# Triangle attention on three blocks of 64 keys, with both rows of a pair read in one operation

**Trace summary.** One profiled execution on the slowest core, in us unless ns is written; L12 is line 12 of the kernel. 1 busy time (PEld: TensorE's weight loads), 2 busy tenths in 40 slices (PEclk: granted clock), 3 DMA queues, 4 the chain that ended last, 5 costly groups with the idle time before them and its releaser, 6 DMA issues.

```text
span 647.6 us, 34834 instructions
## 1 busy us (share of the span) xinstructions
PE 602.3 (93%) x14162; PEld 419.6 (65%) x14162; DVE 528.2 (82%) x799; ACT 510.4 (79%) x1026; POOL 398.0 (61%) x347
## 2 busy tenths in 40 slices
PE   5768499989999999999999999999999999999994
PEld 4543276656767677767677767677776777676763
DVE  4777368868888888888888888888888888888895
ACT  4659487867888888888888888888888888888882
POOL 5728146655666666666666666666666666666663
PEclk9978699989999999999999999999999999999998
DMA  9900112222222222222222222222222222222211
GB/s 271 321 20 3 44 33 58 70 52 75 65 64 66 73 73 69 64 67 67 73 73 71 58 65 73 73 72 66 64 66 73 73 70 64 67 67 73 73 52 42
DMA packets 56835, 47.94 MB, mean 74 GB/s; under 512 B 7200, under 2 KB 56800, under 8 KB 56800
## 3 DMA queue, kind: packets, MB, share of 16 engines
q1 hardware_dynamic: 56800, 47.48, 27.3%
HBM read 19.14 MB, written 9.44 MB: 44 GB/s over the span
## 4 chain that ended last, share of the span: by engine, by line
PE 82%; SPq 4%; DMA 4%; DVE 4%; issue 3%; ACT 3%; POOL 0%; DVEq 0%; ACTq 0%; POOLq 0%
PE ps L875 19%; PE ps L835 19%; PE ps L861 13%; PE ps L883 11%; PE ps L899 8%; PE ps L852 6%; PE ps L844 5%; DMA x_dup<-x_all 3%; SPq L291 2%; DVE x_all L601 1%; ACT x_sq L441 1%; DMA x_all<-in_x 1%; SPq L292 1%; PE ps L733 1%; ACT x_all L400 1%
## 5 line engine op out<-in xcount | busy, mean ns | idle before, releaser
L369 POOL TENSOR_TENSOR prob<-prob,ebias 128x768 f32<-128x768 f32 x192 | 271.3, 1413 | 210.5 <-ACT prob L486 210.5
L672 DVE RECIPROCAL rec<-den 128x192 f32<-128x192 f32 x192 | 257.4, 1342 | 0.1
L653 DVE SCALAR_TENSOR_TENSOR prob<-ps,mask_f,bias 128x768 f32<-128x768 f32 x192 | 153.8, 801 | 21.3 <-PE ps L835 19.9
L835 PE MATMUL ps<-qk 32*64 32x192 f32 (+1 forms) x3072 | 148.0, 350 | 1.1 <-DVE prob L653 1.1
L492 ACT ACTIVATE prob<-prob 128x768 f32<-128x768 f32 x192 | 133.9, 698 | 10.6 <-DVE prob L653 4.7
L486 ACT ACTIVATE prob<-ps 128x768 f32<-128x768 f32 x192 | 126.4, 658 | 1.7 <-PE ps L835 1.0
L835 PEld LDWEIGHTS ps<-qk 32*64 32x64 f32 (+1 forms) x3072 | 85.6, 158 | 43.3 <-issue 30.2
L665 DVE SCALAR_TENSOR_TENSOR den<-e_gate,ps 128x192 f32<-128x192 f32 x192 | 61.9, 352 | 56.1 <-PE ps L883 56.0
L861 PE MATMUL ps<-x_dup,w_qk 64*128 64x384 f32 x384 | 90.3, 547 | 12.6 <-DMA x_dup<-x_all 5.9
L875 PE MATMUL ps<-prob,v_keys 128*32 128x192 f32 x1536 | 100.2, 331 | 0.9 <-ACT v_keys L472 0.9
L362 POOL TENSOR_TENSOR o_gated<-o_sb,rec 128x384 f32<-128x384 f32 x96 | 96.6, 1007 | 5.4 <-DVE rec L672 5.4
(11 more groups left out here) (107 smaller groups left out, 564.0 us busy)
## 6 DMA issues: line engine op xcount, KB each, us to landing
x_dup<-x_all SPq DMA_DIRECT2D x192, 96.0 KB, 2.1
x_all<-in_x SPq DMA_DIRECT2D x12, 768.0 KB, 7.0
x_nat<-in_x SPq DMA_DIRECT2D x96, 96.0 KB, 1.9
out<-o_out SPq DMA_DIRECT2D x96, 96.0 KB, 1.7
wv_in<-in_L_conv_w_v SPq DMA_DIRECT2D x2, 32.0 KB, 5.9
wg_in<-in_L_conv_w_g SPq DMA_DIRECT2D x2, 32.0 KB, 6.0
wq_sb<-in_L_conv_w_q SPq DMA_DIRECT2D x1, 32.0 KB, 6.3
wk_sb<-in_L_conv_w_k SPq DMA_DIRECT2D x1, 32.0 KB, 5.4
```

The lines of the kernel that those rows point to most:

```text
L369: pool.tensor_tensor(tile, tile, table, ALU.mult).then_inc(p_high, 1)
L653: dve.scalar_tensor_tensor(out=probs_of(par, heads, part), in0=scored(heads, part), scalar=mask_f[:, part:part + 1], in1=table, op0=ALU.mu ...
L672: dve.reciprocal(rec[:, par, r, :], den[:, r, :]).then_inc(rec_ok, 1)
L835: last = pe.matmul(dst, qk[rows, par, 1, r, keys], qk[rows, par, 0, r, :], start=True, stop=True, tile_position=(E * h, at))
```

**Old kernel.**

| what | value |
|---|---|
| device time, median of 3 | 646.84 us (646.24 to 648.14) |
| device time of the profiled execution | 649.44 us |
| span in the profile | 647.6 us |
| PE busy | 602.3 us, 93% of the span, 14162 matmuls |
| DVE busy | 528.2 us, 82% |
| ACT busy | 510.4 us, 79% |
| POOL busy | 398.0 us, 61% |
| granted TensorE clock, 200 to 600 us | 1.00 |
| PE share of the chain that ended last | 82% |
| DVE residual, L680, 128x192 | mean 357 ns |
| ACT value copy, L472, 128x256, two a pair | mean 382 ns |
| ACT output copy, L463 and L465, 128x192, one each a pair | mean 331 ns |

**Task.**

```python
def _L0_conv_ref(pairwise_repr, mask, w_q, w_k, w_v, w_g, b_g, w_b, w_o):
    B, N, D, H, DH = (1, 192, 64, 4, 32)
    scale = DH ** (-0.5)
    x = pairwise_repr
    bias = einsum('bijd,dh->bhij', x, w_b)
    q, k, v = (einsum('brnd,dhe->brhne', x, w.reshape(D, H, DH)) for w in (w_q, w_k, w_v))
    scores = einsum('brhie,brhje->brhij', q, k) * scale + bias[:, None]
    scores = where(mask[:, None, None, None, :], scores, -1e9)
    attn = softmax(scores, axis=-1)
    o = einsum('brhij,brhje->brhie', attn, v)
    o = o.transpose(0, 1, 3, 2, 4).reshape(b, n, n, h * dh)
    gates = sigmoid(x @ w_g + b_g)
    return o * gates @ w_o
# x is (1, 192, 192, 64) f32; the result is x + _L0_conv_ref(group_norm(x, 32 groups), ...)
```

**Modification.** The loop's keys are three blocks of 64. A block of both rows stands on the 128 partitions, 64 for each row, in scores, probabilities, bias tables and values. TensorE uses tiles of 64x32 for the query/key, gate, value and attention products, 32x64 for the scores, and 128x32 for the output product. PSUM is laid out anew: scores take banks 0 to 5, query/key shares banks 2 and 3 with them, gates and values banks 4 and 5, and the output product moves to banks 6 and 7 beside outputs and sums. The outputs of both rows are copied in one operation, likewise their denominators and the values. The bias addition of the branch that runs is a plain addition without the mask factor. The order of every engine's step changes, the x_dup copy runs four pairs ahead, and ahead of the loop VectorE, not ScalarE, writes `bias_rows`, each block twice. In the diff below, removed lines are shown where an operation stays and its form changes; of the other functions only the new lines stand, and the old ones are in the listing above.

```diff
+        SIX_BANKS = ((2, 0, 1), (3, 4, 5))
         qk_ps = bank[:, QK_BANK:QK_BANK + 2, 0:UW]
+        gate_ps = bank[:, GV_BANK:GV_BANK + 2, 0:N]
+        v_ps = bank[:, GV_BANK:GV_BANK + 2, N:N + HE + HE // 2]
         o_ps = [bank[:, O_BANK + r, 0:N] for r in range(2)]
         sum_ps = [bank[:, O_BANK + r, N:2 * N] for r in range(2)]
-        gate_ps = bank[:, O_BANK:O_BANK + 2, 0:N]
-        v_ps = bank[:, O_BANK:O_BANK + 2, N:N + 2 * HE]
+        both_o = bank[:, O_BANK:O_BANK + 2, 0:N]
+        both_sums = bank[:, O_BANK:O_BANK + 2, N:2 * N]
         OUT_AT = UW
         HALF_OUT = PAIR // 2
-        out_ps = bank[:, 2:4, OUT_AT:OUT_AT + HALF_OUT]
+        out_ps = bank[:, O_BANK:O_BANK + 2, OUT_AT:OUT_AT + HALF_OUT]
         a_ps = bank[:, 0, :].rearrange("p (h c) -> p h c", h=H)
-        TURN, NORM2_BANK, KEYS_A, KEYS_B = 2, 3, 4, 6
+        TURN, NORM2_BANK, KEYS = 2, 3, (4, 6, 0)
         norm2_ps = bank[:, NORM2_BANK, 0:UW]
...
+        def block_ps(h, c):
+            b = h % 2 * CHUNKS + c
+            return bank[:, SIX_BANKS[h // 2][b // 2], N * (b % 2):N * (b % 2 + 1)]
+        LOW, HIGH = 0, 1
+        def scored(group, part):
             if part == 0:
+                return bank[:, SIX_BANKS[group][0], 0:UW]
+            return bank[:, SIX_BANKS[group][1]:SIX_BANKS[group][2] + 1, 0:UW]
...
+        def six(tile, part):
+            flat = tile.rearrange("p h c n -> p (h c n)")
             if part == 0:
...
                 def step(p, turn4):
+                    par = turn4 % 2
+                    if runs(p - 2):
+                        sp.wait_ge(out_ok, p - 1)
+                        sp.dma_start(out_rows[bass.ds(p - 2, 1), :, :].rearrange("a p w -> p (a w)"),
+                                     o_out[:, par, :]).then_inc(stored[par], 16)
+                    if runs(p):
+                        sp.dma_start(x_nat[:, par, :], x_pairs[bass.ds(p, 1), :, :].rearrange("a p w -> p (a w)")).then_inc(nat_in[par], 16)
+                    if runs(p) and runs(p + DEEP):
+                        sp.wait_ge(v_mm, p + 1)
+                        duplicate(p + DEEP, turn4)
...
+            for q in range(DEEP):
+                sp.wait_ge(p_norm, 1 if q < 2 else 3)
+                duplicate(q, q)
             by_bound(sp, moves)
...
                     act.wait_ge(pv_mm, q + 1)
                     after(act, og_ok, q - 1)
-                    act.activation(o_sb[:, par, 1, :], o_ps[1], ACT.Copy).then_inc(oc_ok, 1)
-                    act.wait_ge(den_ok, 2 * q + 1)
-                    act.activation(o_sb[:, par, 0, :], o_ps[0], ACT.Copy).then_inc(oc_ok, 1)
-                def values(p, par):
-                    act.wait_ge(v_mm, p + 1)
-                    after(act, pv_mm, p - 1)
-                    for r in range(2):
-                        act.activation(v_keys[:, par, r, :], v_ps[:, r, :], ACT.Copy).then_inc(v_ok, 1)
-                def gates(q, four):
+                    act.activation(o_sb[:, par, :, :], both_o, ACT.Copy).then_inc(oc_ok, 2)
+                def values(q, par):
+                    after(act, pv_mm, q - 1)
+                    act.activation(v_keys[:, par, :, :], v_ps, ACT.Copy).then_inc(v_ok, 1)
+                def gates(q, par):
                     act.wait_ge(v_mm, q + 1)
-                    after(act, den_ok, 2 * q - 6)
-                    act.activation(e_gate[:, four, :, :], gate_ps, ACT.Exp,
+                    after(act, den_ok, 2 * q - 2)
+                    act.activation(e_gate[:, par, :, :], gate_ps, ACT.Exp,
                                    bias=neg_bg[:, :], scale=-1.0).then_inc(g_ok, 1)
...
+                def probs_bare(q, par, part):
+                    act.wait_ge(s_mm[part], q + 1)
+                    after(act, pv_mm, q - 1)
+                    act.activation(six_in_banks(probs_of(par, HIGH), part), scored(HIGH, part), ACT.Exp).then_inc(e_ok[part], 1)
+                def probs_low(q, par, part):
+                    act.wait_ge(s_ok[part], q + 1)
+                    tile = six(probs_of(par, LOW), part)
                     act.activation(tile, tile, ACT.Exp).then_inc(p_low, 1)
...
                 def step(p, turn4):
                     par = turn4 % 2
                     if runs(p):
+                        o_copy(p, par)
+                    if runs(p + 2) and not guard:
+                        probs_bare(p + 2, par, 0)
+                        probs_bare(p + 2, par, 1)
+                        probs_low(p + 2, par, 0)
+                    if runs(p + 3):
+                        qk_copy(p + 3)
+                    if runs(p + 2):
+                        gates(p + 2, par)
+                        values(p + 2, par)
                         if guard:
+                            probs_guarded(p + 2, par)
                         else:
+                            probs_low(p + 2, par, 1)
                 if not guard:
...
+            def rows_out(b):
+                dve.wait_ge(p_bias, DEPTH * (b + 1))
+                dve.tensor_copy(bias_rows[:, b, :, :, :, :].rearrange("p r c d k -> p (r c) d k"),
+                                rows_of_bias(b).rearrange("p (m k) -> p m k", k=KC).unsqueeze(2).to_broadcast([P, 2 * CHUNKS, 2, KC])).then_inc(p_rows, 1)
...
+                def scores(q, par, part):
+                    dve.wait_ge(s_mm[part], q + 1)
+                    after(dve, pv_mm, q - 1)
+                    dve.tensor_tensor(six_in_banks(probs_of(par, LOW), part), scored(LOW, part),
+                                      six_in_banks(bias[:, 0:H // 2, :, :], part), ALU.add).then_inc(s_ok[part], 1)
...
+                def denominators(q, par):
                     dve.wait_ge(pv_mm, q + 1)
                     dve.wait_ge(g_ok, q + 1)
                     after(dve, rec_ok, 2 * q)
-                    for r in range(2):
-                        if r == 1:
-                            dve.wait_ge(oc_ok, 2 * q + 1)
-                        dve.scalar_tensor_tensor(out=den[:, r, :], in0=e_gate[:, four, r, :], scalar=1.0, in1=sum_ps[r],
-                                                 op0=ALU.add, op1=ALU.mult).then_inc(den_ok, 1)
+                    dve.wait_ge(oc_ok, 2 * q + 2)
+                    dve.scalar_tensor_tensor(out=den[:, :, :], in0=e_gate[:, par, :, :], scalar=1.0, in1=both_sums,
+                                             op0=ALU.add, op1=ALU.mult).then_inc(den_ok, 2)
...
-                    if not guard and runs(q + 3):
-                        dve.wait_ge(e_ok[1], q + 4)
...
                     par = turn4 % 2
                     if runs(p):
+                        denominators(p, par)
+                    if runs(p + 2):
                         if guard:
+                            masked_scores(p + 2, par)
+                            halves(p + 2, par)
+                            subtract_max(p + 2, par)
+                        else:
+                            scores(p + 2, par, 0)
+                            scores(p + 2, par, 1)
+                    if runs(p - 2):
+                        residual(p - 2, par)
+                    if runs(p):
+                        reciprocals(p, par, 0)
+                        reciprocals(p, par, 1)
                 steps(dve, step)
...
+                def score(q):
+                    pe.wait_ge(qk_ok, q + 1)
+                    after(pe, v_ok, q)
+                    after(pe, s_ok[1], q)
+                    for c in range(CHUNKS):
+                        if c == 2:
+                            pe.wait_ge(s_first, q + 1)
+                        for h in range(H):
+                            for r in range(2):
+                                rows, half = slice(E * h, E * (h + 1)), slice(KC * r, KC * (r + 1))
+                                last = pe.matmul(block_ps(h, c)[half, :], qk[rows, 1, r, KC * c:KC * (c + 1)], qk[rows, 0, r, :],
+                                                 start=True, stop=True, tile_position=(E * h, KC * r))
+                        last.then_inc(s_mm[c - 1] if c > 0 else s_first, 1)
+                def project_qk(q, four):
+                    pe.wait_ge(dup_in[four], 8 * (q - four) + 32)
+                    after(pe, s_ok[0], q)
                     if not guard:
+                        after(pe, e_ok[0], q)
+                    apart(q)
+                    for a in range(2):
+                        rows = slice(C * a, C * (a + 1))
                         for h in range(H):
+                            cols = slice(h * E, (h + 1) * E)
+                            last = pe.matmul(qk_ps[cols, a, :], w_qk[rows, cols], x_dup[rows, four, :, :].rearrange("p r n -> p (r n)"),
+                                             start=True, stop=True, tile_position=(C * a, h * E))
+                    last.then_inc(qk_mm, 1)
+                def gate(q, four):
+                    if guard:
+                        pe.wait_ge(s_ok[1], q + 1)
+                    else:
+                        pe.wait_ge(e_ok[1], q + 1)
```

(149 more changed lines are left out.)

217 lines of the change are left out of this document (66 added, 151 removed).

**After the run.** Change in run time: +37.0%.

The changed kernel takes 886.88 us (median of 4, 884.62 to 887.51), the kernel before in the same comparison 647.49 us. The ratio is 1.370, with a 95% interval of 1.366 to 1.374: 239 us slower. The profiled execution has a span of 884.4 us.

The account below looks back on a forecast made before the run. TensorE was taken to bound the loop, with rings near 5.3 us close behind, so 5.42 us a pair instead of 5.70. 0.28 × 96 = 27 us less gives 646.8 − 27 = 620 us, range 604 to 644.

Parts of the forecast that it names:

- TensorE bounds the loop: Steady loop of the kernel before: TensorE sets the pace, 5.70 us a pair, about 100 us outside the loop.
- Two changes of tile shape fewer: TensorE's order in a pair: three borders between tile shapes instead of five, saving about 0.3 us.
- a border: Place where TensorE's matmuls change tile shape; each was put at 0.11 to 0.2 us.
- Twice as many small matmuls: TensorE's products: column work hardly changes, scores three passes of 0.33 us, attention six; 32 short value instructions give nothing.
- The ring of VectorE: Output copy, denominators, scores, residual and next attention wait in a circle: about 5.3 us round, 5.42 us taken a pair.
- The earlier copy of x_dup: Copy of x_dup comes earlier in the loop, taking away an occasional wait of 0.28 us.
- Ahead of the loop nothing is lost: Before the loop: three widened copies on VectorE cost about 1 us more, given back by one drain step fewer.
- The other side: Score matmuls' waits and tiny instructions slower than the 0.35 us step lose 0.45 us a pair: 655 us; slower 0.15.

**Why the prediction was wrong.**

**The main cause of the measured outcome** is one that the prediction never priced: TensorE's loop body outgrew what stays resident, and its instructions are fetched again in each of the 21 passes. The changed kernel takes 886.9 us against 647.5, with 8.4 us a pair in the loop where 5.42 were forecast. Its instruction queue carries 214 packets against 22 before, and TensorE waits nearly 4 us at the start of a pass and about 1 us at several places inside it, in the midst of equal matmuls. With `x_dup` in two slots, the kernel takes 868.8 us with a body of four pairs and 702.1 us with a body of two on every engine, everything else equal: the body's size is worth 167 us, of a loss of 239. That it is TensorE's body and not another engine's follows from the counts: in the changed kernel it alone has more operations than before. The kernel before, with its body doubled to eight pairs and nothing else of its steady work changed, goes from 648.8 to 707.5 us; between 200 and 600 us its TensorE waited 25.9 us with no releaser, most of it at the loop's turns, and 12.2 us for late copies of x_dup. The Trainium skill, page "Runtime: NRT & Kernel Launch", section "Instruction fetch mechanics", says that instructions are refilled in blocks of 16 KiB and that a taken branch to a target outside the resident window stalls for a fetch. The trace of the changed kernel agrees with both: 1.74 MB in 106 packets is 16.4 KB each, and the longest wait stands behind the loop's branch. The same section states 128 KiB, 2048 instructions, for TensorE; by the runs a body with 1728 matmul and load instructions, as the trace counts them, was fetched in every pass, so here the measurement decides for a lower limit, somewhere above the 1152 of the kernel before.

Part of the price is the clock: with the 4 us wait at 409 to 413 us the granted clock fell to 0.50, 1.2 GHz, from 412 to 418 us, and a group of attention matmuls took 2.17 us instead of 1.21. No run separates this part from the waits.

Step by step:

- *TensorE bounds the loop, 5.70 us a pair, with about 100 us outside.* Right for the kernel before.
- *Two changes of tile shape fewer save 0.3 us a pair.* Not shown by any run by itself; and of the 0.11 to 0.2 us taken for a border only the 0.11 stood in a row. With the body of two pairs and the rows read apart, the pair without a turn of the loop takes 411.16 − 405.56 = 5.60 us, 0.1 us less than before; the changes of order, tiles and waits together bring that, not 0.28 us.
- *Twice as many small matmuls in the same columns' time.* Right about their streaming: the attention's two groups of 48 rows follow each other after 0.97 us (415.19 to 416.16 us with the body of two pairs and the rows read apart), which is 0.32 us for 16. The prediction counted the instructions (it says "32 short instructions" and "twice as many tiny instructions") and asked only if they issue fast enough, never how large the body becomes. That is the step that failed: the cost of fetching the body was put at nothing, and it measured 167 us.
- *The ring of VectorE closes at about 5.3 us, the pair at 5.42.* The terms add up to 5.21 us. The operations' sizes held (0.555 us for the joined denominators, forecast near 0.6), but the ring that bounds is another, and this is a second step that failed. The output product now writes the banks of outputs and sums, so it waits for copy and denominators, and the next query/key, gates, values and attention stand behind it on TensorE. With joined reads and a body of two pairs the plain pair took 414.10 − 408.14 = 5.96 us. Copy and denominators in one operation each stand one after the other in that ring; reading them crosswise, row by row, made the kernel 30 us faster, 702.1 to 671.7 us, and took away TensorE's waits for the denominators and for GpSimd's bias product (19.0 and 10.1 us of 400), though VectorE and ScalarE then have more operations.
- *The earlier copy of x_dup removes an occasional 0.28 us wait.* It did not: between 200 and 600 us the matmuls waited for this copy 11 times in the changed kernel, 7.0 us together and up to 0.9 us at once; in the kernel before only the weight loads did, 17 times, 4.7 us together. With a body of two pairs and the copy three pairs ahead, the wait is gone.
- *Ahead of the loop nothing is lost.* Wrong: the first output product starts at 101.85 us, before at 94.91, and that of the seventh pair, which stands in the first step of the loop, at 147.87 us against 130.80. These 17 us are lost by the time the loop starts.
- *The other side: 0.45 us a pair lost to waits and instruction rate, 655 us.* The sum is off: 620 + 0.45 × 96 is 663 us. The direction was named, the mechanism was not: what TensorE waited for was instructions that had yet to be fetched.

With the body of two pairs and the rows read apart the kernel took 671.7 us, still 26 us more than before, 22.7 us by the spans of the profiles. Most of this is lost by the time the loop starts: the seventh pair's output product starts at 147.08 us instead of 130.80, 16 us late. TensorE shows the same short waits there, in a part that runs once and has no turn: an output product of 32 equal matmuls stops after three, and the instruction queue carries 12 packets between 102 and 147 us. In that stretch TensorE's matmuls waited 7.2 us with no releaser. What the 7.6 us are made of that are lost before the first output product, no run shows.

```profile
130.95 0.32 PE L928 MATMUL ps<-wo_sb,o_gated 128*32 128x64 f32 x3
132.13 0.62 PE L928 MATMUL ps<-wo_sb,o_gated 128*32 128x64 f32 x29 [0.86 <-issue]
```

The loop itself adds 7 us: from that product to the one 83 pairs on it takes 635.51 − 147.08 = 488.4 us, before 612.22 − 130.80 = 481.4. In it every second pair, the one with the turn of the loop, took 6.15 us instead of 5.60 (417.31 − 411.16 us); before, no pair of the steady loop stood out by more than 0.1 us. Turn and every second pair coincide in this run, so that the turn is the cause is argued, not shown. Here are the score products of that run, whose starts give these periods:

```profile
411.16 1.29 PE L847 MATMUL ps<-qk 32*64 32x192 f32 x48
...
417.31 1.29 PE L847 MATMUL ps<-qk 32*64 32x192 f32 x48
...
422.90 1.29 PE L847 MATMUL ps<-qk 32*64 32x192 f32 x48
```

**What to carry to other kernels.**

Before splitting matmuls into more and smaller ones, count the instructions of the loop's body (here four for each f32 matmul), and read the instruction queue on the page: packets that grow with the passes mean that the body no longer stays resident. The cure to try first is a shorter body, for which the buffers must allow a shorter period. It does not help the part written out ahead of the loop: 16 to 17 us were lost there with either body. Joining two short reads into one operation saves engine time, but lengthens the path when another engine's read and a matmul stand behind it; crosswise halves can be better on the ring that bounds.

**What the runs showed of the hardware.**

- A body of TensorE with 960 or 1152 matmul and load instructions drew no instruction packets in 200 to 600 us; bodies with 1728, 1920 and 2304 drew 107, 106 to 108 and 84 packets there. By these runs the limit lies between 1152 and 1728.
- The first wait of a pass was 2.9 to 3.5 us in the kernel before with eight pairs, 3.4 to 3.9 us in the changed kernel, and 4.7 to 5.2 us with its query/key products and gates made wide (on TensorE's matmul side); the waits inside a pass, about 1 us, hit streams of equal matmuls that take no semaphore.
- With a body of 960 that stays resident, the pair with the loop's turn was 0.5 us longer: 6.49 against 5.96 us with joined reads, 6.15 against 5.60 us with split ones. With the 1152 of the kernel before, four pairs long, the steady pairs took 5.70 to 5.79 us.
- Waits of about 1 us in the midst of equal matmuls also stand in code that runs once: 12 instruction packets came between 102 and 147 us with a body of two pairs, and a pair took 6.4 to 8.7 us there (split reads) against 5.60 and 6.15 in the loop.
